# Two layers of attention and experts on one core: each engine's list from three walks of the plan, with new places

### What does this kernel compute?

```python
x = L0_attn_x
xn = _layernorm(x, axis=-1)
x = x + _L0_attn_ref(xn, ...) + _L0_ffn_ref(xn, ...)
xn = _layernorm(x, axis=-1)
x = x + _L1_attn_ref(xn, ...) + _L1_ffn_ref(xn, ...)

# _L0_attn_ref: scores among the 16 heads of one token
att = jnp.einsum('bthd,btgd->bthg', q, k) / jnp.sqrt(jnp.float32(Dh))
out = jnp.einsum('bthg,btgd->bthd', jax.nn.softmax(att, axis=-1), v)
# _L0_ffn_ref: top 2 of 8 experts, and a shared one (D = 256)
hid = jax.nn.silu(x @ w_gate[e]) * (x @ w_up[e])
y = y + w_per_expert[:, e:e + 1] * (hid @ w_down[e])
# _L1_attn_ref
x = x + conv(_ln(x))                         # causal, 4 taps, 4 groups
q, k, v = projections of _ln(x)
pooled_k = jnp.cumsum(jnp.cumsum(q, axis=1) / scale * k, axis=1) / scale
x = x + pooled_k * v
x = x + gelu(_ln(x) @ Wb.T + bb) @ Wu.T + bu
# _L1_ffn_ref: top 2 of 14 experts
result = jnp.clip(x + moe_out, -100.0, 100.0)
```

### What was edited?

The planner now walks the plan three times. The first walk goes forwards with the places of the tables, as before. The second goes backwards from the end, with needs and users exchanged and every queue reversed, so that each stage lies as late as it may; the third goes forwards again, with the times of the second as places. Of the two forward walks the list of the one that ends sooner by the planner's own costs is kept. The places in the tables are all new; costs, needs and queues are not changed. Layer norm on VectorE gets one wait ahead of its statistics, for the end of the statistics before, in the place where a list may now put two of them close together. The operations are the same.

```diff
--- before.py
+++ after.py
@@ -169,13 +169,13 @@
-NORM_AT = dict(zip(NORMS, (-30, -28, 2, 4, 1, 99, 28, 134, 279)))
-ROUTE_AT = (-20, 76, -124, 89, 124)
-BLOCKS_AT = ((-10, 60), (58, 87), (85, 152), (149, 180), (-74, -53))
-CHAIN_AT = {0: (-21, 78), 1: (51, 43), 2: (81, 111), 3: (91, 164), 4: (128, 154),
-            5: (134, 119), 6: (185, 282), 7: (214, 256)}
-ATT_AT = (-5, -2, -16, 241, 38, 60, 58, 74, 90, 42, 153, 112, 147, 108, 202, 194)
-MIX_AT = {0: (22, 96, 151, 50), 1: (99, 168, 195, 61)}
+NORM_AT = dict(zip(NORMS, (-315, -681, -631, 425, 110, -745, 517, 852, 90)))
+ROUTE_AT = (-609, -421, 365, 47, -800)
+BLOCKS_AT = ((-790, -561), (244, 2), (105, 1393), (449, 661), (-713, -235))
+CHAIN_AT = {0: (-401, -122), 1: (-105, -200), 2: (-287, -593), 3: (-14, 1493), 4: (-591, 1405),
+            5: (-1072, -1780), 6: (1458, 1210), 7: (547, 440)}
+ATT_AT = (127, 652, 630, 409, 1453, 1248, 493, 243, 254, 527, 630, 571, 863, 63, 1481, 480)
+MIX_AT = {0: (-417, 80, 184, -538), 1: (651, 1121, 246, 1702)}
 class Plan:
@@ -183,7 +183,12 @@
+    ENGINES = ("PE", "ACT", "DVE", "POOL")
     AFTER = {"PE": 0.3, "ACT": 0.2, "DVE": 0.2, "POOL": 0.3}
+    TABLE_LOAD = 1.3
+    WALKS = 3
     def __init__(self):
         self.stages, self.queues = {}, {}
@@ -192,52 +197,70 @@
         self.stages[engine, name] = (cost, at, needs, table)
         self.queues.setdefault((engine, queue), []).append(name)
-    def begin(self, engine, name, ended, free):
-        start = free
-        for need in self.stages[engine, name][2]:
-            late = 0
-            if not isinstance(need[0], str):
-                need, late = need
-            if need not in self.stages:
-                continue
-            if need not in ended:
-                return None
-            if need[0] != engine:
-                late += self.AFTER[need[0]]
-            start = max(start, ended[need] + late)
-        return start
-    def orders(self):
-        at = {queue: 0 for queue in self.queues}
-        ended, free, table = {}, dict.fromkeys(("PE", "ACT", "DVE", "POOL"), 0.0), None
-        found = {engine: [] for engine in free}
+    def links(self):
+        needs, users = {key: [] for key in self.stages}, {key: [] for key in self.stages}
+        for key, (_, _, wanted, _) in self.stages.items():
+            for need in wanted:
+                late = 0
+                if not isinstance(need[0], str):
+                    need, late = need
+                if need in self.stages:
+                    if need[0] != key[0]:
+                        late += self.AFTER[need[0]]
+                    needs[key].append((need, late))
+                    users[need].append((key, late))
+        return needs, users
+    def walk(self, places, queues, needs, tables):
+        at = dict.fromkeys(queues, 0)
+        ended, free, table = {}, dict.fromkeys(self.ENGINES, 0.0), None
+        found = {engine: [] for engine in self.ENGINES}
+        ready_at = {}
         left = len(self.stages)
         while left:
             best = None
-            for engine in free:
+            for engine in self.ENGINES:
                 ready = []
-                for (owner, queue), names in self.queues.items():
+                for (owner, queue), names in queues.items():
                     if owner == engine and at[owner, queue] < len(names):
-                        name = names[at[owner, queue]]
-                        start = self.begin(engine, name, ended, free[engine])
-                        if start is not None:
-                            if self.stages[engine, name][3] not in (None, table):
-                                start += 1.3
-                            ready.append((start, self.stages[engine, name][1], queue, name))
+                        key = engine, names[at[owner, queue]]
+                        if key not in ready_at:
+                            if not all(need in ended for need, _ in needs[key]):
+                                continue
+                            ready_at[key] = max([0.0] + [ended[need] + late for need, late in needs[key]])
+                        start = max(free[engine], ready_at[key])
+                        if tables and self.stages[key][3] not in (None, table):
+                            start += self.TABLE_LOAD
+                        ready.append((start, places[key], queue, key))
                 if ready:
-                    soon = min(ready)[0] + 0.05
-                    start, where, queue, name = min((x for x in ready if x[0] <= soon), key=lambda x: x[1])
+                    soon = min(x[0] for x in ready) + 0.05
+                    start, _, queue, key = min((x for x in ready if x[0] <= soon), key=lambda x: x[1])
                     if best is None or start < best[0]:
-                        best = start, engine, queue, name
-            start, engine, queue, name = best
-            free[engine] = ended[engine, name] = start + self.stages[engine, name][0]
-            if self.stages[engine, name][3] is not None:
-                table = self.stages[engine, name][3]
+                        best = start, queue, key
+            start, queue, key = best
+            engine = key[0]
+            free[engine] = ended[key] = start + self.stages[key][0]
+            if self.stages[key][3] is not None:
+                table = self.stages[key][3]
             at[engine, queue] += 1
-            found[engine].append(name)
+            found[engine].append(key[1])
             left -= 1
-        return found
+        return ended, found
+    def orders(self):
+        needs, users = self.links()
+        backwards = {queue: names[::-1] for queue, names in self.queues.items()}
+        places, shortest = {key: x[1] for key, x in self.stages.items()}, None
+        for n in range(self.WALKS):
+            ended, found = self.walk({key: round(x * 1e4) for key, x in places.items()}, self.queues, needs, True)
+            if shortest is None or max(ended.values()) < shortest:
+                shortest, best = max(ended.values()), found
+            if n < self.WALKS - 1:
+                back, _ = self.walk({key: round(-x * 1e4) for key, x in ended.items()}, backwards, users, False)
+                places = {key: max(back.values()) - x for key, x in back.items()}
+        return best
 def chunk_at(c):
@@ -1380,7 +1403,7 @@
                     L.link(v.scalar_tensor_tensor(step, step, -0.5, v_eps, ALU.mult, ALU.mult))
                     L.link(v.scalar_tensor_tensor(y, step, 1.5, y, ALU.add, ALU.mult))
-            counts = {"mixed": 0, "finished": 0, "y_added": 0}
+            counts = {"mixed": 0, "finished": 0, "y_added": 0, "stats": 0}
             def prep():
                 dve.wait_ge(w_first, 16)
@@ -1398,6 +1421,8 @@
             def norm(layer, batch):
                 tiles = batch_tiles(layer, batch)
                 now, n = slice(tiles.start, tiles.stop), len(tiles)
+                if counts["stats"]:
+                    dve.wait_ge(stats_ready, counts["stats"])
                 if layer == 1:
                     dve.wait_ge(mixed, counts["mixed"])
                     dve.wait_ge(y_added, counts["y_added"])
@@ -1412,6 +1437,7 @@
                     last = v.bn_aggr(mv_all[:, t, :], stats[:, i, :])
                 if (layer, batch) not in DVE_ROOTS:
                     last.then_inc(stats_ready, 1)
+                    counts["stats"] += 1
                     return
                 L.link(last)
                 rstd = rstd_all[:, now]
```

### Where does the old version spend its time?

One profiled execution on the slowest core, in us unless ns is written; L12 is line 12 of the kernel. 1 busy time (PEld: TensorE's weight loads), 2 busy tenths in 40 slices (PEclk: granted clock), 3 DMA queues, 4 the chain that ended last, 5 costly groups with the idle time before them and its releaser, 6 DMA issues.

```text
span 1264.3 us, 18879 instructions
## 1 busy us (share of the span) xinstructions
PE 1040.5 (82%) x5699; PEld 788.8 (62%) x5699; DVE 1037.8 (82%) x1782; ACT 663.3 (52%) x1521; POOL 755.9 (60%) x979
## 2 busy tenths in 40 slices
PE   3834579989799799999965878889898899999995
PEld 2613457777677676766744456766676578767862
DVE  6597999999799998989999999998999864414334
ACT  3323444545353646477423436775756566666761
POOL 4088840688875742051027778778478775676745
PEclk9965679999899899999877888899998999999997
DMA  9870125676665342221011013785465585765982
GB/s 330 288 181 23 40 73 168 197 220 184 188 173 158 107 125 80 84 84 46 13 48 37 29 46 92 224 247 155 135 199 157 158 245 171 222 190 157 294 236 73
DMA packets 179780, 185.80 MB, mean 147 GB/s; under 512 B 23231, under 2 KB 136895, under 8 KB 179551
## 3 DMA queue, kind: packets, MB, share of 16 engines
q1 hardware_dynamic: 118191, 127.62, 34.1%
q0 software_dynamic: 16384, 33.59, 8.8%
q10 hardware_dynamic: 45104, 23.37, 6.4%
HBM read 128.98 MB, written 59.19 MB: 149 GB/s over the span
## 4 chain that ended last, share of the span: by engine, by line
DVE 28%; PE 27%; POOL 27%; issue 12%; ACT 4%; DMA 2%; ACTq 0%; POOLq 0%; DVEq 0%
POOL xs L923 16%; DVE att_work L1576 4%; POOL rows L936 4%; PE M L1059 4%; PE M L1027 4%; DVE att_work L1546 3%; DVE att_work L1550 3%; DVE att_work L1567 3%; PE C L989 2%; PE C L948 2%; DVE act_b L1521 2%; DVE x_all L1593 1%; ACT xn_all L1219 1%; PE A L1088 1%; POOL pool_newton L879 1%
## 5 line engine op out<-in xcount | busy, mean ns | idle before, releaser
L923 POOL DMA_INDIRECT xs<-xn_all,pos_u x256 | 321.7, 1256 | 106.3 <-issue 75.7
L936 POOL DMA_INDIRECT rows<-ys,pos_u x256 | 279.9, 1094 | 86.8 <-issue 75.5
L1027 PE MATMUL M<-xbT,w_ring 128*128 128x128 f32 (+1 forms) x992 | 178.4, 318 | 18.2 <-ACT xbT L1245 13.8
L1059 PE MATMUL M<-w_ring,act_b 128*128 128x128 f32 x1304 | 185.3, 286 | 3.1 <-ACT xbT L1245 1.6
L1059 PEld LDWEIGHTS M<-w_ring,act_b 128*128 128x128 f32 x1304 | 164.5, 194 | 28.9 <-issue 15.3
L1027 PEld LDWEIGHTS M<-xbT,w_ring 128*128 128x128 f32 x992 | 144.0, 197 | 44.0 <-ACT xbT L1245 21.9
L1567 DVE TENSOR_TENSOR att_work<-att_work 128x2048 f32<-128x2048 f32 x64 | 144.7, 2281 | 0.0
L1546 DVE TENSOR_TENSOR att_work<-att_work 128x2048 f32<-128x2048 f32 x64 | 144.6, 2283 | 0.0
L1550 DVE TENSOR_REDUCE att_work<-att_work 128x256 f32<-128x2048 f32 x64 | 143.8, 2275 | 0.0
L1576 DVE TENSOR_REDUCE att_work<-att_work 128x128 f32<-128x2048 f32 x64 | 142.3, 2247 | 0.0
L1255 ACT ACTIVATE act_b<-M,w_ring 128x128 f32<-128x128 f32 x340 | 97.1, 370 | 58.2 <-PE M L1027 58.0
(11 more groups left out here) (271 smaller groups left out, 2071.7 us busy)
## 6 DMA issues: line engine op xcount, KB each, us to landing
w_ring<-packed SPq DMA_DIRECT2D x170, 289.0 KB
xb<-xs SPq DMA_DIRECT2D x163, 128.0 KB
ys<-yb ACTq DMA_DIRECT2D x163, 128.0 KB
w_ring<-wgu SPq DMA_DIRECT2D x78, 256.0 KB
xs<-rows SPq DMA_DIRECT2D x17, 640.0 KB, 8.8
w_ring<-wd SPq DMA_DIRECT2D x78, 128.0 KB
x_all<-x SPq DMA_DIRECT2D x8, 512.0 KB, 11.8
xs<-xn_all,pos_u POOLq DMA_INDIRECT x256, 2.2
```

Source lines behind the costliest of these rows:

```text
L923: pool.indirect_dma_start(xs[ROUTES[r][2]], bass.IndirectOffsetOnAxis(ap=pos_u[:, s, t:t + 1], axis=0), xn_all[:, t, :], None).then_inc(sc ...
L936: pool.indirect_dma_start(rows[:, n % ROWS_RING, t, s, :], None, ys[r], bass.IndirectOffsetOnAxis(ap=pos_u[:, s, at:at + 1], axis=0))\
L1027: last = nc.tensor.matmul(M1[:, f * BT + s * n:f * BT + (s + 1) * n], weights(slot, layer, s)[:, f * P:(f + 1) * P], xbT[:, b % 2, s * n:( ...
L1059: last = nc.tensor.matmul(bank[:, t * D:(t + 1) * D], act_b[:, b % 2, f, t * P:(t + 1) * P], down[:, f * D:(f + 1) * D], start=(layer == 0 ...
```

### What were the times without the change?

| | before |
|---|---|
| median of 3 runs | 1269.56 us (1262.2 to 1270.32) |
| the profiled execution | 1266.09 us, span 1264.3 us |
| TensorE (PE) busy | 1040.5 us, 82% |
| VectorE (DVE) busy | 1037.8 us, 82% |
| ScalarE (ACT) busy | 663.3 us, 52% |
| GpSimd (POOL) busy | 755.9 us, 60% |
| mean granted clock of TensorE | 0.914 |

### Faster or slower?

New time over old: 0.9868, so faster.

The kernel after takes 1251.04 us (median of 4 runs, 1248.98 to 1253.35) against 1269.51 us before (1262.2 to 1270.32): the ratio is 0.9868, with an interval of 0.9825 to 0.991. That is 18.5 us off by the medians (the ratio, which is not that of the medians, makes it 16.8 us): faster, but about half of the 36 us that were forecast.

A forecast was written before the change was run, and what follows sets the result against it. Gain only from idle time: TensorE sets the end of the late stretch, attention on VectorE before it. 28 us from the hole plus some 8 us from attention make 36 us: 1270 - 36 = 1234 us, range 1190 to 1282.

The forecast's parts named there:

- filling TensorE's hole: TensorE idle 42 us from 632 to 790 us: layer 1's expert work and chains done there earlier, 28 us gained.
- The second term: Attention on VectorE, last reductions at 948 to 1004 us, ends earlier as deferrable work moves behind it: some 8 us gained.
- The price of TensorE's time: From 1074 to 1200 us TensorE, busy 123.0 of 126 us, sets the end; 62.7 us of its work is expert blocks.
- The rival, an item too early in a fixed list: Item too early holds its engine's list; another 28.6 us wait at a lane's end makes about 1298 us; slower: 0.17.

### Why the prediction had the direction and not the size

**The main cause of the 18.5 us is an earlier start of one sort, together with late lists that pass it on.** The sort of the third route (layer 1, chunks 0 to 7) uses the memory of the first chain lane and can start only when that lane's second pair is done. The new lists begin the last addition of that pair at 592.7 instead of 616.5 us, and the sort starts at 613 instead of 635 us. GpSimd, which scatters the sorted rows for the experts, stood waiting for it, 76.6 us before and 68.3 us after. With the new lists up to that sort and the old ones behind it the kernel took 1259.98 us against 1267.85 us before, 7.9 us off; with the old lists up to it and the new ones behind it, 1270.15 us, nothing. So the gain begins ahead of the sort, and more than half of it is lost where the late lists do not fit. The lead is not work done ahead: by the start of the sort VectorE has done 10.3 us less than before (568.4 against 578.8 us) and was idle for 11.9 us less, and the new lists have begun no stage by then that the old ones have not. Put off were parts of attention, of the shared expert and of layer 0's last expert block, whose result is copied at 753 instead of 617 us. The sort frees two things, its scatter and the first lane's third pair, and how much of the gain goes through each was not tested; nor was any one put-off stage moved alone.

**The term that failed: filling TensorE's hole.** The prediction saw TensorE idle for 42 us between 632 and 790 us and full from 1074 to 1200 us, and expected 28 us from expert work and chains moved forward. After the change TensorE was still idle there for 41.2 us. Idle time of an engine is no room for work whose inputs do not exist: the sort starts at 613 us, its scatter starts its last transfer at 747 us, and the rows of the first expert block of layer 1 are loaded at 749.5 us; 34.6 of the 41.2 us lie ahead of that. Nor did the chains fill it: TensorE waited there 22.8 us for chain results from ScalarE, and 18.4 us for results of attention and the shared expert from VectorE, which was busy for 149.5 of the 158 us. The trace of before had shown this: the sort at 635 us, the scatter's last transfer at 773 us, the first rows loaded at 776 us. What would have had to be asked of the hole is when the work that was to fill it can start.

**The second term, 8 us from attention ending earlier, had the wrong sign.** Attention's last reduction moved from 994 to 1003 us, and the kernel still ended earlier. Attention does count: with its last reduction cut to half the heads, 68 us less of VectorE, it ended 26 us and the kernel 19 us earlier. But the new lists did not save there.

**The price of TensorE's time was taken as one for one.** The prediction took TensorE to set the end of the late stretch, where it is full, and counted 28 us of hole filled as 28 us off the time. With half of the down product of layer 1's expert blocks left out, TensorE had 34.8 us less to do, and the kernel became 11.8 us faster, a third; behind 985 us, where TensorE is 93% busy, it was three fifths (21.8 us less work, 13.4 us off the stretch). For VectorE it was 19 of 68 us. So each of the two busiest engines returned a part, and neither the whole.

The Trainium skill says, on the page "Perfetto Trace Analysis", in "Identifying the Most-Contended Engine", to find the engine of highest occupancy and to optimise it first, and to judge TensorE's headroom by its useful arithmetic and by the busy share of its weight loads rather than by its matmuls. Here weight loads are busy for 63% and VectorE for 83%, so VectorE comes first. What less work on it returns the rule does not say; here it was 19 us of 68, against 12 of 35 on TensorE.

**The rival, an item too early in a fixed list, was real but in another place.** The prediction feared one more wait at the end of a lane, like VectorE's 28.6 us for the second lane's last transposes (in fact three waits, the longest 21.6 us); these fell to 16.2 us, while an earlier step of the lane waited 26.6 instead of 17.9 us. The mechanism showed where the new lists up to the sort were joined to the old ones behind it: GpSimd stood for 19.0 us at the statistics of a chain's norm with scatters behind it that could run, and a lead of 22.9 us at the start of the scatter was 4.2 us at the start of its last transfer.

The Trainium skill's page "PSUM — Partial Sum Buffer", in "Engine vs sequencer instructions", calls the queues of ScalarE, VectorE and GpSimd strict FIFO. The trace agrees for GpSimd, with those 19.0 us.

**Neither half of the change helps alone.** With the three walks and the old places the kernel took 1270.28 us, with the new places and one walk 1269.16 us, against 1267.85 us before (ratios 1.0023 and 1.0011). The places are numbers that fit this one way of walking; a cause such as "late as may be is better" is not shown by this change. The new wait in front of the norm's statistics costs nothing that shows: VectorE's waits have 11.5 us at those statistics after and 11.3 us before.

### What carries over to other kernels?

Before idle time is counted as room, look in the trace for when the inputs of the work exist that is to fill it; a sort and a scatter that take 134 us in front of it close the room, however idle the engine is. Where several engines run fixed lists in order, a lead won early is worth only what the lists behind it pass on, so lists are to be judged as a whole, and crossing the old and the new ones at one point shows which part wins the time and which part keeps it. A planner's own end named the best of five sets of lists here, but was off by up to 7 us, so smaller differences have to be measured.

### What did the runs show of the hardware that was not expected?

A 128 by 128 fp32 product is two records of 275 ns in the trace that overlap. With half of the down product of layer 1's expert blocks left out, 170 products fewer took 340 records away (1304 to 964 in that line), and only 34.8 us of TensorE's busy time, 0.2 us for each product. Counting records times their duration would have given 94 us. The line in the kernel after, and then in that run:

```profile
L1082 PE MATMUL M<-w_ring,act_b x1304: 272/275/582, 186.5 to 1202.4; 128*128 128x128 f32 x187
```

```profile
L1082 PE MATMUL M<-w_ring,act_b x964: 272/275/582, 186.6 to 1188.3; 128*128 128x128 f32 x193
```
